# Field products: the first weights and tile 0 of x loaded by two DMAs of SyncE's queue

**Profiler page.** The page is one execution under the profiler, slowest core; times in us unless marked ns, Lnnn a source line. Parts: engine busy times, 40 slices in busy tenths (PEclk is TensorE's granted clock), DMA queues, the critical chain, the costliest instruction groups (busy, mean ns, idle before and its releaser), DMA issues.

```text
span 390.9 us, 531 instructions
## 1 busy us (share of the span) xinstructions
PE 37.1 (9%) x117; PEld 26.7 (7%) x117; DVE 335.3 (86%) x116; ACT 5.8 (1%) x19; POOL 72.2 (18%) x27
## 2 busy tenths in 40 slices
PE   2420000021010000031011000021010000000000
PEld 1310000020010000021010000021010000000000
DVE  4999999999999998999999899699998989893000
ACT  2100000000000000000000000000000000000000
POOL 3999640000000590000000009400000000000000
DMA  8999998998989999899998999999999999999996
GB/s 335 398 441 467 413 472 377 472 460 389 472 377 472 454 395 466 383 472 454 395 460 389 472 450 395 460 395 466 454 395 460 395 466 454 395 460 395 466 454 286
DMA packets 5858, 167.35 MB, mean 428 GB/s; under 512 B 2144, under 2 KB 2144, under 8 KB 2400
## 3 DMA queue, kind: packets, MB, share of 16 engines
q1 hardware_dynamic: 5584, 167.29, 99.3%
q10 hardware_dynamic: 272, 0.03, 0.1%
HBM read 3.48 MB, written 163.84 MB: 428 GB/s over the span
## 4 chain that ended last, share of the span: by engine, by line
DMA 45%; DVE 35%; issue 9%; POOL 2%; PE 1%; ACT 0%; SPq 0%; DVEq 0%; POOLq 0%
DMA out_dram<-ring 44%; DVE ring L194 31%; DVE turned L175 4%; POOL ring L153 2%; DMA turned<-rec_bilinear_kernel_dram 1%; PE proj_ps L261 1%; DVE w_sb L166 0%; ACT proj_sb L223 0%; PE xT_ps L253 0%; SPq L124 0%; DVEq L189 0%; POOLq L145 0%; DVEq L164 0%
## 5 line engine op out<-in xcount | busy, mean ns | idle before, releaser
L194 DVE TENSOR_TENSOR ring<-x_sb,proj_ps 128x6400 f32<-128x6400 f32 (+3 forms) x62 | 305.9, 4989 | 15.9 <-DMA out_dram<-ring 14.6
L153 POOL TENSOR_TENSOR ring<-x_sb,proj_sb 128x1600 f32<-128x1600 f32 x20 | 70.8, 3571 | 175.8 <-DMA out_dram<-ring 170.6
L261 PE MATMUL proj_ps<-w_sb,turned 128*128 128x128 f32 (+1 forms) x104 | 35.5, 469 | 273.2 <-DVE ring L194 132.8
L261 PEld LDWEIGHTS proj_ps<-w_sb,turned 128*128 128x128 f32 (+1 forms) x104 | 25.3, 317 | 283.5 <-DVE ring L194 139.9
L175 DVE STREAM_TRANSPOSE turned<-x_sb 32x416 f32<-32x416 f32 (+1 forms) x48 | 28.1, 586 | 1.4
L253 PE MATMUL xT_ps<-turned,x_sb 128*128 128x128 f32 (+1 forms) x13 | 5.3, 423 | 4.5 <-DMA x_sb<-in_r_inputs_dram 4.5
L236 ACT COPY turned<-xT_ps 128x128 f32<-128x128 f32 (+1 forms) x13 | 3.3, 266 | 33.2 <-DVE ring L194 23.2
L223 ACT COPY proj_sb<-proj_ps 128x128 f32<-128x128 f32 x5 | 1.3, 266 | 158.6 <-PE proj_ps L261 158.6
L166 DVE COPY w_sb<-turned 32x64 f32<-32x64 f32 x4 | 0.7, 184 | 3.0 <-DMA turned<-rec_bilinear_kernel_dram 2.9
L253 PEld LDWEIGHTS xT_ps<-turned,x_sb 128*128 128x128 f32 (+1 forms) x13 | 2.8, 223 | 4.5 <-issue 4.5
L236 ACT ACT_TABLE_LOAD x1 | 1.3, 1283 | 1.2 <-PEq L307 1.2
## 6 DMA issues: line engine op xcount, KB each, us to landing
out_dram<-ring SPq DMA_DIRECT2D x20, 7200.0 KB, 33.4
out_dram<-ring SPq DMA_DIRECT2D x4, 1600.0 KB, 7.5
out_dram<-ring SPq DMA_DIRECT2D x1, 5600.0 KB, 17.3
out_dram<-ring SPq DMA_DIRECT2D x1, 4000.0 KB, 11.1
x_sb<-in_r_inputs_dram SPq DMA_DIRECT2D x1, 2400.0 KB, 9.6
x_sb<-in_r_inputs_dram SPq DMA_DIRECT2D x2, 400.0 KB, 3.9
w_sb<-rec_bilinear_kernel_dram SPq DMA_DIRECT2D x2, 44.0 KB, 8.9
w_sb<-rec_bilinear_kernel_dram SPq DMA_DIRECT2D x2, 40.0 KB, 8.2
```

The source lines that it names most:

```text
L153: nc.gpsimd.tensor_tensor(out=ring[:, slot * ROW:(slot + 1) * ROW].rearrange("p (j e) -> p j e", e=E), in0=x_sb[:, x_col:x_col + ROW].rear ...
L194: nc.vector.tensor_tensor(out=ring[:, slot * ROW:(slot + fields) * ROW].rearrange("p (i j e) -> p i j e", i=fields, e=E), in0=x_sb[:, x_co ...
L261: nc.tensor.matmul(proj_ps[:, bank:bank + rows], source, w_sb[0:rows, f * E:f * E + rows], start=True, stop=True).then_inc(projected, 1)
```

**Timings so far.**

| what | value |
| --- | --- |
| time, three runs | 392.1, 392.1, 392.66 us, median 392.1 us |
| profiled execution: own time, span | 392.16 us, 390.9 us |
| busy: VectorE, GpSimd, TensorE, ScalarE | 86%, 18%, 9%, 1% of the span |
| moved by DMA | 167.35 MB, mean 428 GB/s |
| issues on SyncE: first and second half of tile 0, other tiles of x | 0.74, 1.17, 1.65 us |
| first product of VectorE starts | 6.45 us |
| first product of GpSimd starts | 7.43 us |

**Computes.**

```python
# inputs: x (512, 50, 32) float32, bilinear_kernel (50, 32, 32) float32
proj = jnp.einsum('bfe,feg->bfg', x, bilinear_kernel)
out = proj[:, :, None, :] * x[:, None, :, :]
return out.reshape(B, field_size * field_size, embedding_size)   # (512, 2500, 32)
```

**Change tried.** The DMA for the first eight fields' weights moves from ScalarE's queue to the front of SyncE's. The two DMAs for the halves of tile 0 become one, with rows of 6400 bytes, and all that waited for a half now waits for the whole tile.

```diff
         def load_and_store(sp):
-            sp.dma_start(x_sb[:, 0:HEAD], x_rows[:, 0:HEAD]).then_inc(x_head_loaded, 16)
-            sp.dma_start(x_sb[:, HEAD:ROW], x_rows[:, HEAD:ROW]).then_inc(x_tile_loaded, 16)
+            sp.dma_start(w_first_fields, w_rows[:, 0:FIRST, :]).then_inc(w_first_loaded, 16)
+            sp.dma_start(x_sb[:, 0:ROW], x_rows[:, 0:ROW]).then_inc(x_tile_loaded, 16)
             sp.dma_start(x_sb[:, ROW:TILES * ROW], x_rows[:, ROW:TILES * ROW]).then_inc(x_rest_loaded, 16)
...
         def gpsimd_program(pool):
...
-            pool.wait_ge(x_head_loaded, 16)
             pool.wait_ge(x_tile_loaded, 16)
...
         def vector_program(dve):
...
-            dve.wait_ge(x_head_loaded, 16)
             dve.wait_ge(x_tile_loaded, 16)
...
         def scalar_program(act):
-            act.dma_start(w_first_fields, w_rows[:, 0:FIRST, :]).then_inc(w_first_loaded, 16)
...
             def transpose(n):
...
-                if a <= F // 2 < b:
-                    pe.wait_ge(x_tile_loaded, 16)
...
             pe.wait_ge(ident_ready, 1)
-            pe.wait_ge(x_head_loaded, 16)
+            pe.wait_ge(x_tile_loaded, 16)
             transpose(0)
```

More of the change, by code:

```diff
@@ L85, in field_products_kernel @@
         proj_ps = ps("proj_ps", [P, BANKS * 512])
-        x_head_loaded = sem("x_head_loaded")
         x_tile_loaded = sem("x_tile_loaded")
```

**Outcome.** About level: a run takes 0.32% more time than it did.

The changed kernel took 393.54 us (median of nine runs, 393.25 to 393.75) against 392.13 us for the kernel before (nine runs, 391.92 to 392.81). The ratio is 1.0032 with a 95% interval of 1.0024 to 1.0041: slower by 1.41 us. The profiled execution took 393.6 us with a span of 392.3 us.

What follows compares the result with a forecast made beforehand. The prediction took the 16 DMA engines to bound the kernel. To 392.1 us it added 0.5 us of late start and took off 0.1 us for longer rows: 392.5 us, range 391.8 to 393.3 us.

Steps and rivals of the forecast that it cites:

- That the end moves only where the DMA engines run dry, at the start: 16 DMA engines: their queue fills 99.3% of the span, so without saved work only running dry before the first stores counts.
- That the whole tile would land at 5.2 to 5.3 us: Load of x's tile 0: issued at about 1.15 us, whole by 5.2 to 5.3 us, starting TensorE 0.75 us later.
- That 0.2 us of this was slack behind the weights: First projection: it waited until 5.52 us for copied weights, so 0.2 us of TensorE's 0.75 us delay was slack.
- That 0.5 of 0.55 us would reach the end: VectorE, GpSimd and first store move by about 0.55 us; little spare DMA work from 10 to 12 us passes 0.5 on.
- That fewer, longer rows would give 0.1 us back: Merged load of tile 0: fewer, longer rows take 0.1 us off the time.
- The way to a slower end, an issue of 1.0 us for the weights on SyncE: SyncE's strided weights take 1.0 us to issue, x comes 0.6 us later still: 393.1 us; chance of slower 0.32.

**Why the time came out 1.4 us longer.**

The change made the kernel 1.41 us slower (393.54 against 392.13 us) because tile 0 of x is released to TensorE at 6.10 us instead of 4.50 us. All products start 1.42 us later. The 16 DMA engines, which are busy for 99% of the span, run short of work twice in the first 25 us, before the first store and before the fourth, and do not make that up. Counted in bytes moved, they are 1.4 us of work behind the kernel before at 26 us, and still are at 380 us. With the loads left as they were and the products alone brought 0.84 us later, the kernel took 1.00 us longer.

- **That the end moves only where the DMA engines run dry, at the start:** right, but for the limit "until the first stores are there": a part was lost after the first three stores had been issued (counted in bytes, the engines were 1.1 us of work behind at 22 us and 1.4 us at 26 us). The queue's share fell from 99.3% to 99.0% of a span longer by 1.4 us, and from 10 to 12 us the engines moved 218 GB/s instead of 307.
- **That the whole tile would land at 5.2 to 5.3 us:** wrong, and this is the step that failed. It took the second half's landing time, about 4.05 us after its issue at 1.17 us, for a whole tile issued at the same moment. The 4.05 us were already a little short, for they were reckoned from TensorE's start and not from the landing: the second half landed after 4.2 us. And the second half had the first ahead of it, on its way since 0.74 us, while the whole tile has all of its 819 KB still to move at 1.17 us. It landed after 4.8 us, near 6.0 us, and TensorE began 1.60 us later, not 0.75. Counted from the first issue of x, the last byte of the tile took 4.7 us before and 4.8 us after: the issue of the weights, 0.43 us, was passed on. The Trainium skill, "DMA: Bandwidth & Descriptors", section "Anatomy of one DMA", fits a DMA from GpSimd's path as about 2.0 us and its bytes at 436 GB/s; an estimate from it is 3.9 us for this tile. The traces, on SyncE's queue, have 4.8 us, and 4.6 us with the weights left on the other queue; these decide.
- **That 0.2 us of this was slack behind the weights:** right. 1.60 us at TensorE became 1.42 us at the first product, 0.18 less; the weights, copied by 3.4 us, were early for nothing. The estimate of 0.55 us for this shift was off only by the landing time.
- **That 0.5 of 0.55 us would reach the end:** right in kind, and a little low: 1.41 us, against a shift of 1.42 us. The place was only half right. The prediction looked at the gap before the first store. That gap costs, as a run shows in which VectorE alone was 1.48 us late (1.00 us longer). But filling it, with a first store of one field at 9.62 us, left the changed kernel at 393.46 us. The fourth store, of fields 6 to 10, waits for GpSimd's fourth product and finds the engines nearly out of work as well: with GpSimd alone made late, the engines stood at 26 GB/s from 23 to 24 us, and the kernel took 1.34 us longer. With both late, as the change makes them, it was 1.41 us and not the sum: what is lost at the first place is not waited for again at the second.
- **That fewer, longer rows would give 0.1 us back:** not seen; the term had no row behind it. With one DMA for the tile and the weights left where they were, the tile, issued at 0.74 us, landed after 4.6 us, near 5.3 us. The second half of before landed at 1.17 + 4.2 = 5.4 us. With the weights ahead of x it was 6.0 us in one DMA and 6.05 us in two. So the longer rows did no harm either: what costs is the wait for all of the tile.
- **The way to a slower end, an issue of 1.0 us for the weights on SyncE:** the time came out slower, but not by this. The issue took 0.38 us.

Of the two parts of the change, the weights ahead of x alone made the kernel 0.43 us longer and the single DMA for the tile alone 0.95 us. Together these are 1.38 us of the 1.41 us. The first puts x one issue later, and with the weights ahead and both halves kept the DMA engines were 0.7 us of work behind by 10 us; the second makes the first transposition, which needs four fields, wait for fifty.

One thing is left open. The landings of the stores show the lag in steps: 0.8 us for the first three stores, 1.1 to 1.2 us from the fourth to the ninth (114.2 us before and 115.3 us after, with the roundings of the trace), and 1.4 us from the tenth on (131.5 and 132.9 us). The last step is no third loss, since in bytes the engines are 1.4 us behind from 26 us on. Why the landings show it only at the tenth store stays open: a store has landed when the last of its bytes is there, and the traces don't show single engines.

**What to carry to other kernels.**

The first load should be no larger than the first operation needs (here, waiting for fifty fields and not for twenty-five cost 0.95 us); when it is merged, its landing is reckoned from all the bytes still to move at its issue. In a kernel like this one, which keeps its DMA engines busy for 99% of the span, a late first product is not made up later: the time is lost wherever the engines have no stock of stores left. To know what a delay costs, look for every moment at which that stock is empty, and delay one producer at a time: filling the first gap gained nothing here, because the time was lost at the second one behind it.

**What the hardware showed that was not expected.**

The 32 KB of first weights landed after 1.7 us when they went ahead of x on the same queue, after 3.8 to 4.2 us on ScalarE's queue beside the halves of x, and after 4.8 us there beside the whole tile with its 6400-byte rows. The other queue was no fast lane; what went on beside it set its time. The Trainium skill, "DMA: Bandwidth & Descriptors", section "Queues, rings and completion order", says that each DMA engine takes turns between the queues that have work for it, a packet at a time; the three times agree with that, though no run shows the turns themselves.

In the profile of the changed kernel TensorE's granted clock fell to half, 1.2 GHz, near 20 us, when TensorE had had nothing to do since 16.8 us:

```profile
18.00:20.00 2.00, 0.00 (x0) 0.00 (x0) 2.00 (x2) 0.00 (x0) 2.00 (x2) 0.98 1.11 474
20.00:21.00 1.00, 0.00 (x0) 0.00 (x0) 1.00 (x1) 0.00 (x0) 1.00 (x1) 0.50 1.02 435
```

In the profile of the kernel before it stayed at 2.4 GHz, but that is not the change: of 26 executions of that kernel beside the experiments, 11 kept the full clock and 15 did not. It cost nothing that was seen: their medians are 392.21 and 392.17 us. Two of the nine executions of the changed kernel kept the full clock, and they took 393.5 and 393.65 us, with a median of 393.54 us for all nine.
